# Layer 1's pieces and the norms of groups 1 to 3 moved between the two FFN products

## The chip, the cores and the metric

One Trainium2 chip, all 8 of its cores. Each core runs the same program on its own batch element of 2048 tokens and talks to no other core. The metric is the device time of the slowest core in microseconds (us).

## The reference, cut to what matters

```
x  = L0_attn_x                                   # (8, 2048, 1024), one batch element per core
xn = layernorm(x)
s  = recurrent attention(xn)                     # width 64
g  = silu(gelu(xn @ tern(W1).T + b1) @ tern(W2).T + b2)   # 1024 -> 4096 -> 1024
x  = x + s * g                                   # end of layer 0
xn = layernorm(x)                                # "ln2" below
q  = round(xn * 127 / max|xn|)                   # 8 bits per token
dt = clip(softplus(q @ Wdt), .001, 1);  b, c = q @ Wx
alpha = exp(dt * A);  prefix = cumprod(alpha)    # along the tokens
h  = prefix * cumsum(dt * b / prefix_shifted)
y  = h * tanh(c)
x  = x + y * silu(xn @ tern(weight).T)           # end of layer 1
```

All four layer weights are made ternary or three-valued first. Both cumulative operations run along the tokens, so a group of tokens needs the last column of the group before it.

## The kernel before, in words

The 2048 tokens of a core are 4 groups of 512. Activations lie feature-major: X[g] is 128 partitions x 8 chunks x 512 tokens. The order of work is written out by hand for each engine; each engine takes its instructions strictly in the order written, and semaphores join them.

TensorE (`@blk.tensor`) does these stages, and the change concerns the last five:

- FFN1 of a group (`ffn1`, L412): 32 steps p of 8 matmuls each, 128x512. ScalarE drains each step with a gelu (`gelu`, L963). Groups 2 and 3 use four PSUM banks (4 to 7), so step p waits until the gelu of step p - 4 is done.
- FFN2 of a group (`ffn2`, L431): 8 output chunks c of 4 steps r, each step 8 matmuls; its step number is p = 4c + r. Chunk c is followed by the epilogue: ScalarE's `silu` (L985, issued at the next r == 0), a small matmul `omm` (L446) with the attention's states, VectorE's `ep` (L711, a multiply and an add with x in the ring `xring`, issued at r == 2 two chunks later), ScalarE's `cast` (L991) and SyncE's store and next load of the ring (`xstore`, `xload`). `silu` of chunk i waits for `ep` of chunk i - 2 (L988: two `sgate` buffers). The eps, silus and casts of the last chunks stand behind the loop over p.
- Layer 1 of a group (`l1`, L453) is 8 pieces, one per 128 features. A piece is 4 x 8 matmuls into banks 0 to 3 (dt, b, c, gate). VectorE and ScalarE then hand it back and forth: `l1_evac` (L718: z, b, c out of PSUM, clamp), ScalarE `l_dt` (Exp, Ln), `l1_rec_a` (L733), ScalarE `l_al` (Exp), `l1_rec_b` (L739: multiply and two scans of 512 tokens), ScalarE `l_gates` (Tanh, Silu) and `l_abs`, and `l1_tail` (L750: a third scan, then y; GpSimd adds y to the output by DMA). The last matmuls of a piece (w == 3) wait for the gate of the piece before (L462).
- ln2 of a group (`ln2_at` on three engines) is spread over numbered points p: transposes of X at p = 3 to 6 with `stat2` on VectorE, `rstd2` at 7 (ScalarE, Ln and Exp), `nmr2` at 8, and then for each of 4 token tiles tt, beginning at p = 9 + 4 tt: `norm2` (two ScalarE passes), `tr_back` of the normed tile (PE, 1 later), `amax2` on VectorE, `qround` (ScalarE, 2 later), `back_x`, `quant2`, `tr_back` of the quantized tile (PE, 4 later) and `back_q` (5 later). `rho` and `rho_out` end it.

The stages in order: FFN2 of group 2 with ln2 of group 1 at its p; the pairs "piece of layer 1 of group 1, then 4 steps of FFN1 of group 3", 8 times; FFN2 of group 3 with ln2 of group 2; the 8 pieces of layer 1 of group 2 with ln2 of group 3 between them (4 points p to a piece); the 8 pieces of layer 1 of group 3. Ahead of them lie the first norm, the attention, FFN1 and FFN2 of groups 0 and 1 and layer 1 of group 0.

In the pairs, VectorE's order is the tail of the piece before and then this piece:

```
if s:
    l1_tail(g - 1, s - 1)
n = l1_evac(g - 1, s)
...
n = l1_rec_a(g - 1, s, n)
l1_rec_b(g - 1, s, n)
```

Of the kernel before, what the change touches and what calls it, by code (L numbers as in the profile page):

```python
# [24 lines left out]
DC = D // 128  # L25
J = FF // 128
G = 4
GW = S // G
TT = GW // 128
# [14 lines left out]
def build_core():  # L44
# [23 lines left out]
    with contextlib.ExitStack() as EX:  # L68
# [135 lines left out]
        TD = 20  # L204
# [51 lines left out]
            return range(TD * p // 32, TD * (p + 1) // 32)  # L256

        QS = (3, 0, 1, 0)


        @blk.sync
# [111 lines left out]
        def _(e):  # L373
# [21 lines left out]
            for n in range(32):  # L395
                a, c = n // DC, n % DC
# [106 lines left out]
            def ln2_at(g, p):  # L503
                if 3 <= p < 7:
                    tr_stat(g, p - 3)
                if p >= 10 and (p - 10) % 4 == 0 and (p - 10) // 4 < TT:
                    tr_back(g, (p - 10) // 4, False)
                if p >= 13 and (p - 13) % 4 == 0 and (p - 13) // 4 < TT:
                    tr_back(g, (p - 13) // 4, True)
                if p == 26:  # L510
                    rho(g)

            scale(wsum["w1"], 0)
# [13 lines left out]
                    ffn2(0, c, r)  # L527
            for g in range(1, G):
                for c in range(DC):
                    if c == 0:  # L530
                        omm(g - 1, 6) if g == 1 else None
                    if c == 0:
                        omm(g - 1, 7) if g == 1 else None
                    if c >= 2:
                        omm(g, c - 2)
                    for r in range(4):
                        if g == 1 and 4 * c + r == 2:
# [5 lines left out]
                for c in range(DC):  # L543
                    for w in range(4):
                        l1(g - 1, c, w)
                    if g == 3:
                        for w in range(4):
                            ln2_at(3, 4 * c + w)
                    if g < 3:
                        for r in range(4):  # L550
                            if g == 2 and c == 0 and r == 0:
                                e.wait_ge(s_xback, 16)
                            ffn1(g + 1, 4 * c + r)
            for c in range(DC):
                for w in range(4):
                    l1(3, c, w)
# [3 lines left out]
        def _(e):  # L560
# [246 lines left out]
            def back_x(g, tt):  # L807
                e.tensor_copy(X[g][:, :, tt * 128:(tt + 1) * 128], tb3(nb(g, tt)))._wait_ge(s_t2, 4 * g + tt + 1).then_inc(s_e2, 1)
# [6 lines left out]
            def ln2_at(g, p):  # L815
                if 3 <= p < 7:
                    stat2(g, p - 3)
                if p == 8:
                    nmr2(g)
                if p >= 9 and (p - 9) % 4 == 0 and (p - 9) // 4 < TT:  # L820
                    amax2(g, (p - 9) // 4)
                if p >= 11 and (p - 11) % 4 == 0 and (p - 11) // 4 < TT:
                    back_x(g, (p - 11) // 4)
                if p >= 12 and (p - 12) % 4 == 0 and (p - 12) // 4 < TT:
                    quant2(g, (p - 12) // 4)
                if p >= 14 and (p - 14) % 4 == 0 and (p - 14) // 4 < TT:
                    back_q(g, (p - 14) // 4)

            for c in range(DC):
                if c >= 2:  # L830
# [18 lines left out]
            for g in range(1, G):  # L849
                for p in range(J):  # L850
                    c, r = p // 4, p % 4
                    if g > 1 and p == 0:
                        l1_tail(g - 2, DC - 1)
# [8 lines left out]
                for s in range(DC):  # L862
                    if g < 3:
                        if s:
                            l1_tail(g - 1, s - 1)
                        n = l1_evac(g - 1, s)
                        if g == 1 and s < 6:
                            for b in range(TD + 2 * s, TD + 2 * s + 2):
                                clip(J + b)
                        n = l1_rec_a(g - 1, s, n)  # L870
                        l1_rec_b(g - 1, s, n)
                    else:
                        n = l1_evac(2, s)
                        if s:
                            l1_tail(2, s - 1)
                        ln2_at(3, 4 * s)
                        n = l1_rec_a(2, s, n)
                        ln2_at(3, 4 * s + 1)
                        l1_rec_b(2, s, n)
                        ln2_at(3, 4 * s + 2)  # L880
                        ln2_at(3, 4 * s + 3)
            for s in range(DC):
                n = l1_evac(3, s)
                if s:
# [9 lines left out]
        def _(e):  # L894
# [145 lines left out]
            def ln2_at(g, p):  # L1040
                if p == 7:
                    rstd2(g)
                if p >= 9 and (p - 9) % 4 == 0 and (p - 9) // 4 < TT:
                    norm2(g, (p - 9) // 4)
                if p >= 11 and (p - 11) % 4 == 0 and (p - 11) // 4 < TT:
                    qround(g, (p - 11) // 4)
                if p == 27:
                    rho_out(g)

            def l_dt(k, s):  # L1050
# [15 lines left out]
            for c in range(DC):  # L1066
                for i in range(4 * c, 4 * c + 2):
                    if act_abs(i):
                        absa(i)
                if c >= 1:  # L1070
                    silu(0, c - 1)
                if c >= 3:
                    cast(0, c - 3)
                for i in range(4 * c + 2, 4 * c + 4):
                    if act_abs(i):
                        absa(i)
            for g in range(1, G):
                for p in range(J):
                    c, r = p // 4, p % 4
                    if g == 1 and p == 0:  # L1080
                        silu(0, 7)
                        cast(0, 5)
                        cast(0, 6)
                        cast(0, 7)
                        e.wait_ge(s_scd, 3)
                    if r == 0 and c >= 1:
                        silu(g, c - 1)
                    ln2_at(g - 1, p)
# [9 lines left out]
                for s in range(DC):  # L1098
                    k = (g - 1) * DC + s
                    if g < 3 and s:  # L1100
                        for p in range(4 * s - 4, 4 * s):
                            gelu(g + 1, p)
                    l_dt(k, s)
                    if g == 3:
                        ln2_at(3, 4 * s)
                    if g == 1 and s < 6:
                        for b in range(TD + 2 * s, TD + 2 * s + 2):
                            tern(J + b)
                    l_al(k)
                    if g == 3:  # L1110
                        ln2_at(3, 4 * s + 1)
                    l_gates(k, s)
                    if g == 3:
                        ln2_at(3, 4 * s + 2)
                    l_abs(k)
                    if g == 3:
                        ln2_at(3, 4 * s + 3)
                if g < 3:
                    for p in range(28, 32):
                        gelu(g + 1, p)  # L1120
            for s in range(DC):
                k = 3 * DC + s
                l_dt(k, s)
# [95 lines left out]
```

## Time and profile before

| | us |
|---|---|
| median of 3 runs | 961.2 (958.9 to 963.71) |
| the profiled execution: its own time | 960.71 |
| its span on the slowest core (core 6) | 958.0 |
| spans of the 8 cores | 948.5 to 958.0 |
| TensorE, VectorE, ScalarE, GpSimd busy | 800.5, 675.7, 629.6, 107.2 |

The profile's rows are from core 6. Times are us from the first instruction; PE is TensorE's matmuls, PEld its weight loads, DVE VectorE, ACT ScalarE, POOL GpSimd, SP SyncE. In a timeline row the columns are start, duration, engine, line, operation, output and inputs, shapes, count, and in brackets the idle time of the engine before it and what ended it. Matmuls overlap, so the duration of a matmul row (7.07 for 32) is a little longer than the distance to the next (6.91).

### The profile page before, as it was taken

The page shows a single profiled execution, that of the slowest core. Times are in us where ns is not written, and L with a number is a line of the kernel's source. Part 1 is how long each engine was busy: PE and PEld are TensorE (multiplying, and loading weights), DVE is VectorE, ACT ScalarE, POOL GpSimd, SP SyncE. Part 2 cuts the span into 40 slices and gives each one's busy share as a digit, 9 for nine tenths or more (in the row PEclk, how much of TensorE's full clock was granted, in tenths as well). Part 3 has the DMA queues.
Part 4 walks back from the last instruction along what each step waited for, and adds up shares of the span by engine and source line. Part 5 has one row for each costly group of instructions (what it writes and reads, how often), then busy time and mean ns, then how long its engine had stood idle before and what let it go on. Part 6 is the DMA issues. An engine that isn't in the chain of part 4 may idle for free.

```text
span 958.0 us, 11482 instructions; the slowest of 8 cores (948.5 to 958.0 us)
## 1 busy us (share of the span) xinstructions
PE 800.5 (84%) x3798; PEld 361.3 (38%) x3798; DVE 675.7 (71%) x1098; ACT 629.6 (66%) x780; POOL 107.2 (11%) x102
## 2 busy tenths in 40 slices
PE   1576579999997999999979999999999854777861
PEld 1521134444443444443434544444444422333320
DVE  4877789744435674778865548888453888899996
ACT  3479689899444784888865447877452555756563
POOL 0033200000000000111110001211100121222222
PEclk9955579999999999999989999999999967799896
DMA  8998159289897686431130231111012101111222
GB/s 238 350 347 292 54 151 327 100 241 292 243 302 247 190 210 202 122 66 34 22 67 12 67 99 23 13 21 23 12 56 67 34 11 21 13 22 23 24 24 31
DMA packets 34553, 112.38 MB, mean 117 GB/s; under 512 B 4224, under 2 KB 4480, under 8 KB 33216
## 3 DMA queue, kind: packets, MB, share of 16 engines
q1 hardware_dynamic: 29600, 101.17, 33.8%
q0 software_dynamic: 4896, 10.49, 8.6%
q8 instruction: 31, 0.51, 0.2%
q14 instruction: 26, 0.21, 0.1%
HBM read 93.82 MB, written 17.83 MB: 117 GB/s over the span
## 4 chain that ended last, share of the span: by engine, by line
PE 41%; ACT 20%; DVE 18%; issue 10%; DMA 8%; SPq 2%; POOL 0%; DVEq 0%; ACTq 0%; POOLq 0%
PE ps L442 15%; PE ps L428 11%; PE ps L465 10%; ACT stage L961 5%; DMA outT<-xring 4%; ACT hqb L968 3%; DVE l_all L729 2%; DVE l_all L753 2%; PE ps L492 2%; DMA xtile<-x 2%; DVE l_all L761 2%; DMA stage<-l1p 2%; DVE l_all L747 1%; DVE l_all L724 1%; ACT L1058 1%
## 5 line engine op out<-in xcount | busy, mean ns | idle before, releaser
L465 PE MATMUL ps<-xslot,l1q 128*128 128x512 bf16 x1024 | 244.4, 400 | 25.1 <-ACT l_all L1061 24.9
L428 PE MATMUL ps<-xslot,w1q 128*128 128x512 bf16 x1024 | 228.2, 384 | 11.4 <-ACT hqa L968 4.1
L442 PE MATMUL ps<-hqb,w2q 128*128 128x512 bf16 x768 | 179.4, 385 | 7.3 <-ACT hqb L968 7.3
L465 PEld LDWEIGHTS ps<-xslot,l1q 128*128 128x128 fp8e4 x1024 | 103.3, 102 | 159.8 <-issue 54.0
L428 PEld LDWEIGHTS ps<-xslot,w1q 128*128 128x128 fp8e4 x1024 | 100.5, 99 | 136.5 <-issue 20.1
L1143 POOL TENSOR_TENSOR l_all<-l_all 128x512 f32<-128x512 f32 x32 | 52.4, 1638 | 588.3 <-ACT l_all L1061 561.3
L442 PEld LDWEIGHTS ps<-hqb,w2q 128*128 128x128 fp8e4 x768 | 72.8, 99 | 91.7 <-issue 17.4
L961 ACT ACTIVATE stage<-stage,scl 128x1024 int32<-128x1024 f32 x64 | 71.9, 1137 | 0.9 <-DVE scl L847 0.9
L698 DVE TENSOR_REDUCE absc<-stage 128x1 f32<-128x1024 f32 x48 | 57.8, 1211 | 13.4 <-DMA stage<-l1p 13.4
L1055 ACT ACTIVATE l_all<-l_all 128x512 f32<-128x512 f32 x32 | 20.2, 630 | 67.8 <-DVE l_all L735 67.8
L989 ACT ACTIVATE sgate<-ps,vp 128x512 f32<-128x512 f32 x32 | 21.9, 684 | 62.5 <-PE ps L442 61.5
L968 ACT ACTIVATE hqb<-ps,vp 128x512 bf16<-128x512 f32 x96 | 60.8, 688 | 1.5 <-PE ps L428 1.2
L442 PE MATMUL ps<-hqa,w2q 128*128 128x512 bf16 x256 | 56.5, 379 | 0.0
L1052 ACT ACTIVATE l_all<-l_all 128x512 f32<-128x512 f32 x32 | 20.2, 630 | 48.9 <-DVE l_all L730 48.9
L694 DVE TENSOR_SCALAR w2q<-stage 128x1024 fp8e4<-128x1024 int32 x32 | 22.2, 694 | 35.2 <-ACT stage L961 35.2
L1148 POOL DMA_DIRECT2D outT<-l_all x32 | 28.1, 878 | 165.7 <-DVE l_all L765 165.7
L380 PE MATMUL ps<-identb,xtok 128*128 128x128 bf16 x128 | 15.5, 296 | 32.9 <-ACT xtok L914 32.2
L1058 ACT ACT_TABLE_LOAD x32 | 41.1, 1283 | 0.6
L714 DVE TENSOR_TENSOR sgate<-ps,sgate 128x512 f32<-128x512 f32 x32 | 21.9, 685 | 26.6 <-PE ps L451 25.8
L716 DVE TENSOR_TENSOR xring<-sgate,xring 128x512 f32<-128x512 f32 x32 | 22.1, 692 | 25.6 <-DMA xring<-xT 24.7
L1051 ACT ACT_TABLE_LOAD x31 | 39.8, 1283 | 0.6
L694 DVE TENSOR_SCALAR l1q<-stage 128x1024 fp8e4<-128x1024 int32 x32 | 21.9, 686 | 25.3 <-ACT stage L961 25.3
(147 smaller groups left out, 1188.3 us busy)
## 6 DMA issues: line engine op xcount, KB each, us to landing
stage<-l1p SPq DMA_DIRECT2D x58, 512.0 KB, 6.8
stage<-w2p SPq DMA_DIRECT2D x53, 512.0 KB, 10.4
w1f<-w1p SPq DMA_DIRECT2D x8, 2048.0 KB, 38.7
xtile<-x SPq DMA_DIRECT2D x16, 512.0 KB, 15.9
xring<-xT SPq DMA_DIRECT2D x32, 256.0 KB, 4.7
outT<-xring SPq DMA_DIRECT2D x32, 256.0 KB, 2.5
outT<-l_all POOLq DMA_DIRECT2D x32, 256.0 KB, 4.7
xnspill<-xslot POOLq DMA_DIRECT2D x1, 1024.0 KB, 5.9
```

What stands on the lines that cost most here:

```text
L428: m = e.matmul(bank(b), w1q[p][:, c * 128:(c + 1) * 128], X[g][:, c, :], start=(c == 0), stop=(c == DC - 1))
L442: m = e.matmul(bank(4 + c % 2), w2q[j][:, c * 128:(c + 1) * 128], hq(g)[j][:], start=(T == 0), stop=(T == J - 1))
L465: m = e.matmul(bank(w), l1q[4 * c + w][:, d * 128:(d + 1) * 128], src[:, d, :], start=(d == 0), stop=(d == DC - 1))
L694: e.tensor_scalar(dst[:], stg[SLOT[tern_src(T)]].bitcast(I32)[:], 1.0, -1.0, Alu.min, Alu.max, saturate=False)._wait_ge(s_tw, T + 1).then_ ...
L698: e.tensor_reduce(absc[:, col:col + 1], stg[SLOT[key]][:], AxX, Alu.add, apply_absolute_value=True)._wait_ge(s_S[SLOT[key]], CNT[key]).the ...
L716: e.tensor_add(xr[i % 3][:], sg[i % 2][:], xr[i % 3][:])._wait_ge(s_t, i + 1).then_inc(s_x1, 1)
L961: e.activation(stg[k].bitcast(I32)[:], stg[k][:], Act.Copy, scale=wrec[nm])._wait_ge(s_S[k], CNT[key]).then_inc(s_tw, 1)
L968: e.activation(hq(g)[p][:], bank(b), Act.Gelu, bias=b1v[:, p:p + 1])._wait_ge(s_f1, q + 1).then_inc(s_gelu, 1)
L1051: e.activation(L["z"], L["z"], Act.Exp, bias=bdt[:, s:s + 1])._wait_ge(s_z, k + 1).then_inc(s_ez, 1)
L1058: e.activation(cbuf[k % 2], cbuf[k % 2], Act.Tanh, bias=bx[:, 8 + s:9 + s])._wait_ge(s_ct, k + 1).then_inc(s_tanh, 1)
L1143: e.tensor_mul(L["gt"], L["h"], L["gt"])._wait_ge(s_gate, k + 1).then_inc(s_hg, 1)
L1148: e.dma_start(out=outT[c * 128:(c + 1) * 128, g * GW:(g + 1) * GW], in_=cbuf[k % 2], accum_op=Alu.add)._wait_ge(s_y, k + 1).then_inc(s_acc ...
```

## The change

ln2 of groups 1 to 3 takes 2 points per token tile instead of 4 (`pitch`). The 8 pieces of layer 1 of group 1 go: four into FFN2 of group 2 (before steps 21, 24, 27, 30), four paired with the first half of FFN1 of group 3. ln2 of group 2 goes to the second half of FFN1 of group 3. Of layer 1 of group 2 six pieces go into FFN2 of group 3 (before steps 0, 5, 10, 16, 21, 26), and the last two carry the whole ln2 of group 3 (`N3STEP`). Layer 1 of group 3 stays as it is. In every moved piece VectorE does `l1_tail` of the piece before behind `l1_evac` instead of ahead of it.

```diff
+        LP = {1: {}, 2: {21: 0, 24: 1, 27: 2, 30: 3}, 3: {0: 0, 5: 1, 10: 2, 16: 3, 21: 4, 26: 5}}
+        N2STEP = [(3, 4), (5, 6), (7, 8)] + [(j + 6,) for j in range(3, 16)]
+        N3STEP = ((3, 4), (5, 6), (7, 8, 9, 10), (11, 12), (13, 14), tuple(range(15, 22)))
+        def pitch(g):
+            return 4 if g == 0 else 2
+        def at_tt(g, p, off):
+            q = p - 9 - off
+            return q // pitch(g) if q >= 0 and q % pitch(g) == 0 and q // pitch(g) < TT else None
...
 # @blk.tensor
-                        ln2_at(g - 1, 4 * c + r)
+                        if g < 3:
+                            ln2_at(g - 1, p)
+                        if p in LP[g]:
+                            for w in range(4):
+                                l1(g - 1, LP[g][p], w)
                         ffn2(g, c, r)
                 omm(g, 6)
                 omm(g, 7)
...
+                if g == 2:
+                    e.wait_ge(s_xback, 16)
+                    for c in range(4):
+                        for w in range(4):
+                            l1(1, 4 + c, w)
+                        for r in range(4):
+                            ffn1(3, 4 * c + r)
+                    for j in range(16):
+                        for q in N2STEP[j]:
+                            ln2_at(2, q)
+                        ffn1(3, 16 + j)
+            for s in range(2):
+                for w in range(4):
+                    l1(2, 6 + s, w)
+                for u in range(3):
+                    for q in N3STEP[3 * s + u]:
+                        ln2_at(3, q)
...
 # @blk.vector
+            def l1_piece(k):
+                g, s = k // DC, k % DC
+                n = l1_evac(g, s)
+                if s or g == 3:
+                    l1_tail((k - 1) // DC, (k - 1) % DC)
+                n = l1_rec_a(g, s, n)
+                l1_rec_b(g, s, n)
...
+                    if g < 3:
+                        ln2_at(g - 1, p)
+                    if p in LP[g]:
+                        l1_piece((g - 1) * DC + LP[g][p])
                     if r == 2 and c >= 2:
                         ep(g, c - 2)
...
+                if g == 2:
+                    for s in range(4, DC):
+                        l1_piece(DC + s)
+                    l1_tail(1, DC - 1)
+                    for j in range(16):
+                        for q in N2STEP[j]:
+                            ln2_at(2, q)
+            for s in range(2):
+                n = l1_evac(2, 6 + s)
+                l1_tail(2, 5 + s)
+                for q in N3STEP[3 * s]:
+                    ln2_at(3, q)
+                n = l1_rec_a(2, 6 + s, n)
+                for q in N3STEP[3 * s + 1]:
+                    ln2_at(3, q)
+                l1_rec_b(2, 6 + s, n)
+                for q in N3STEP[3 * s + 2]:
+                    ln2_at(3, q)
...
 # @blk.scalar
                     if r == 0 and c >= 1:
                         silu(g, c - 1)
-                    ln2_at(g - 1, p)
+                    if g < 3:
+                        ln2_at(g - 1, p)
+                    if p in LP[g]:
+                        l_piece((g - 1) * DC + LP[g][p])
                     if r == 3 and c >= 3:
                         cast(g, c - 3)
...
+                if g == 2:
+                    for s in range(4, DC):
+                        if s > 4:
+                            for p in range(4 * s - 20, 4 * s - 16):
+                                gelu(3, p)
+                        l_piece(DC + s)
+                    for p in range(12, 16):
+                        gelu(3, p)
+                    for j in range(16):
+                        for q in N2STEP[j]:
+                            ln2_at(2, q)
+                        if j:
+                            gelu(3, 15 + j)
+                    gelu(3, 31)
...
```

On ScalarE, `l_piece` is `l_dt`, `l_al`, `l_gates` and `l_abs` of one piece, and the two last pieces of group 2 have the points of `N3STEP` behind `l_dt`, behind `l_al` and behind `l_abs`.

## Rows read from the trace of the kernel before

**Rows 1.** Windows by stage: us; PE, PEld, DVE, ACT, POOL busy; clock, DMA share, GB/s
```profile
494.60:562.90 68.30, 67.11 (x368) 31.96 (x368) 29.68 (x63) 27.20 (x32) 0.87 (x1) 0.97 0.17 47
562.90:675.40 112.50, 110.67 (x512) 50.04 (x513) 91.94 (x139) 85.36 (x107) 18.85 (x15) 1.00 0.18 29
675.40:741.70 66.30, 65.07 (x369) 31.45 (x370) 29.86 (x63) 27.18 (x32) 0.88 (x1) 1.00 0.17 49
741.70:846.80 105.10, 68.80 (x329) 32.27 (x330) 88.74 (x160) 60.09 (x69) 17.28 (x12) 0.79 0.13 18
846.80:958.00 111.20, 70.81 (x289) 29.03 (x286) 99.36 (x140) 64.53 (x77) 24.73 (x20) 0.85 0.22 26
```

**Rows 2.** TensorE's waits, 494 to 960: for whom, us, times, longest
```profile
PE ps L492 <- ACT xn1tok_b L1027: 17.3, 4, 9.8
```

**Rows 3.** Chain of waits in the pairs, the matmuls of one piece
```profile
576.94 6.91 PE ps L465 x32
```

**Rows 4.** Timeline of FFN2 of group 2, two transposes with one step between them
```profile
506.20 0.61 PE L482 MATMUL ps<-identb,xslot 128*128 128x128 bf16 x8
...
508.38 0.61 PE L482 MATMUL ps<-identb,xslot 128*128 128x128 bf16 x8
```

**Rows 5.** Timeline, end of FFN2 of group 3 and the piece behind it
```profile
740.31 0.69 ACT L989 ACTIVATE sgate<-ps,vp 128x512 f32<-128x512 f32 x1 [6.13 <-PE ps L442]
...
741.25 0.37 PE L451 MATMUL ps<-states,owb 64*128 64x512 bf16 x1 [0.66 <-ACT sgate L989]
...
741.69 7.07 PE L465 MATMUL ps<-xslot,l1q 128*128 128x512 bf16 x32
...
743.62 0.75 DVE L724 SCALAR_TENSOR_TENSOR l_all<-ps,scl,rhorow 128x512 f32<-128x512 f32 x1 [0.17 <-PE ps L465]
...
747.74 0.42 DVE L730 TENSOR_SCALAR l_all<-l_all 128x512 f32<-128x512 f32 x1
```

**Rows 6.** Timeline of VectorE, a piece of group 3 up to the next
```profile
860.93 0.72 DVE L724 SCALAR_TENSOR_TENSOR l_all<-ps,scl,rhorow 128x512 f32<-128x512 f32 x1
...
863.41 0.42 DVE L730 TENSOR_SCALAR l_all<-l_all 128x512 f32<-128x512 f32 x1
...
867.34 0.48 DVE L735 TENSOR_SCALAR l_all<-l_all,sm 128x512 f32<-128x512 f32 x1
...
871.63 0.72 DVE L724 SCALAR_TENSOR_TENSOR l_all<-ps,scl,rhorow 128x512 f32<-128x512 f32 x1
```

**Rows 7.** Timeline, TensorE at the start of two FFN2 stages
```profile
494.64 7.39 PE L442 MATMUL ps<-hqb,w2q 128*128 128x512 bf16 x24 [5.51 <-ACT hqb L968]
...
675.41 5.34 PE L442 MATMUL ps<-hqb,w2q 128*128 128x512 bf16 x24 [1.77 <-ACT hqb L968]
```

**Rows 8.** Timeline, ScalarE in the pairs
```profile
659.03 2.42 ACT L968 ACTIVATE hqb<-ps,vp 128x512 bf16<-128x512 f32 x4
...
661.47 1.28 ACT L1051 ACT_TABLE_LOAD   x1
...
662.76 0.72 ACT L1051 ACTIVATE l_all<-l_all,vp 128x512 f32<-128x512 f32 x1
...
667.34 0.63 ACT L1055 ACTIVATE l_all<-l_all 128x512 f32<-128x512 f32 x1 [0.55 <-DVE l_all L735]
...
671.54 1.28 ACT L968 ACT_TABLE_LOAD   x1
```

**Rows 9.** Timeline, ln2 of group 3: a stat2 pass, a norm2, the piece behind
```profile
761.03 0.69 DVE L771 BATCH_NORM_STATS2 bst<-ps 128x6 f32<-128x512 bf16 x1
...
777.27 1.19 ACT L1023 ACTIVATE x1n_b<-ps,rs 128x1024 f32<-128x1024 bf16 x1
...
780.50 9.56 PE L465 MATMUL ps<-xslot,l1q 128*128 128x512 bf16 x32
...
789.04 0.42 DVE L730 TENSOR_SCALAR l_all<-l_all 128x512 f32<-128x512 f32 x1
```

**Rows 10.** Groups of instructions, 494.6 to 958: ln2's largest on VectorE
```profile
L789 DVE TENSOR_REDUCE amx<-x1n_b 128x1 f32<-128x1024 f32 x12 | 14.6, 1220 | 27.7 <-ACT x1n_b L1023 27.7
```

More of the change, by code:

```diff
@@ L505, in ln2_at @@
                     tr_stat(g, p - 3)
[L506 to L510, printed above, removed]
+                if at_tt(g, p, 1) is not None:
+                    tr_back(g, at_tt(g, p, 1), False)
+                if at_tt(g, p, 4) is not None:
+                    tr_back(g, at_tt(g, p, 4), True)
+                if p == 14 + 3 * pitch(g):
                     rho(g)
@@ L529, in _ @@
                 for c in range(DC):
[L530 to L533, printed above, removed]
+                    if g == 1 and c == 0:
+                        omm(0, 6)
+                        omm(0, 7)
                     if c >= 2:
@@ L536, in _ @@
                     for r in range(4):
[L537 removed]
+                        p = 4 * c + r
+                        if g == 1 and p == 2:
                             scale(scl[:, 2:5], 2)
[L539 removed]
+                        if g < 3:
[3 more added lines that the diff above has]
+                                l1(g - 1, LP[g][p], w)
                         ffn2(g, c, r)
@@ L819, in ln2_at @@
                     nmr2(g)
[L820 to L827, printed above, removed]
+                if at_tt(g, p, 0) is not None:
+                    amax2(g, at_tt(g, p, 0))
+                if at_tt(g, p, 2) is not None:
+                    back_x(g, at_tt(g, p, 2))
+                if at_tt(g, p, 3) is not None:
+                    quant2(g, at_tt(g, p, 3))
+                if at_tt(g, p, 5) is not None:
+                    back_q(g, at_tt(g, p, 5))
+            def l1_piece(k):
[5 more added lines that the diff above has]
+                l1_rec_b(g, s, n)
             for c in range(DC):
@@ L861, in _ @@
                 ep(g, 7)
-                for s in range(DC):
-                    if g < 3:
+                if g == 1:
+                    for s in range(DC):
                         if s:
-                            l1_tail(g - 1, s - 1)
-                        n = l1_evac(g - 1, s)
-                        if g == 1 and s < 6:
+                            l1_tail(0, s - 1)
+                        n = l1_evac(0, s)
+                        if s < 6:
                             for b in range(TD + 2 * s, TD + 2 * s + 2):
                                 clip(J + b)
[L870 to L881, printed above, removed]
+                        n = l1_rec_a(0, s, n)
+                        l1_rec_b(0, s, n)
+                if g == 2:
[16 more added lines that the diff above has]
+                    ln2_at(3, q)
             for s in range(DC):
@@ L1042, in ln2_at @@
                     rstd2(g)
[L1043 to L1047, printed above, removed]
+                if at_tt(g, p, 0) is not None:
+                    norm2(g, at_tt(g, p, 0))
+                if at_tt(g, p, 2) is not None:
+                    qround(g, at_tt(g, p, 2))
+                if p == 15 + 3 * pitch(g):
                     rho_out(g)
@@ L1076, in _, with l_piece @@
                         absa(i)
+            def l_piece(k):
+                s = k % DC
+                l_dt(k, s)
+                l_al(k)
+                l_gates(k, s)
+                l_abs(k)
             for g in range(1, G):
@@ L1097, in _ @@
                 cast(g, 7)
[L1098 to L1117, printed above, removed]
@@ L1118, in _ @@
-                if g < 3:
-                    for p in range(28, 32):
-                        gelu(g + 1, p)
+                if g == 1:
+                    for s in range(DC):
+                        if s:
+                            for p in range(4 * s - 4, 4 * s):
+                                gelu(2, p)
+                        l_dt(s, s)
+                        if s < 6:
+                            for b in range(TD + 2 * s, TD + 2 * s + 2):
+                                tern(J + b)
+                        l_al(s)
+                        l_gates(s, s)
+                        l_abs(s)
+                    for p in range(28, 32):
+                        gelu(2, p)
@@ L1121, in _ @@
+            for s in range(2):
+                k = 2 * DC + 6 + s
+                l_dt(k, 6 + s)
+                for q in N3STEP[3 * s]:
+                    ln2_at(3, q)
+                l_al(k)
+                for q in N3STEP[3 * s + 1]:
+                    ln2_at(3, q)
+                l_gates(k, 6 + s)
+                l_abs(k)
+                for q in N3STEP[3 * s + 2]:
+                    ln2_at(3, q)
             for s in range(DC):
```

18 lines of the change are left out of this document (6 added, 12 removed).

## The prediction

> **What bounds the kernel now.** I began with the chain of waits, which gives no single engine (TensorE, ScalarE and VectorE all hold a share), so a mean over the span says nothing and the stages have to be read one by one. The windows show five of them that the change touches [rows 1]; the 494.6 us ahead of them stay as they are. In the first three TensorE is busy for 67.1 of 68.3, 110.7 of 112.5 and 65.1 of 66.3 us at a granted clock of 0.97 to 1.00: TensorE bounds them, and VectorE idles for more than half of both FFN2 stages. In the fourth, layer 1 of group 2 with ln2 of group 3, TensorE is busy for 68.8 of 105.1 us and VectorE for 88.7; TensorE waits there for normed tiles, 17.3 us in four waits, the longest 9.8 [rows 2]. In the fifth VectorE is busy for 99.4 of 111.2. A piece of layer 1 costs TensorE 6.91 us [rows 3] and VectorE 10.7 us, from its first operation to the next piece's [rows 6]. So a piece moved under an FFN2 should trade 10.7 us or more for 6.9. The question is what waits come with it, and what ln2 of group 3 costs once only two pieces lie around it.
>
> **Stage A, FFN2 of group 2 with ln2 of group 1 and four pieces.** The base is 68.3 us [rows 1]. It gains four pieces: 4 x 6.91 = 27.6. The denser ln2: between tiles TensorE has two steps and two transposes. A step is a quarter of 6.91, 1.73; with one transpose it takes 2.18 [rows 4], so a transpose is 0.45 and a tile 4.4 us, 4.8 with the epilogue's small matmuls. A tile's chain is: norm2 2 passes of 1.19 [rows 9] and qround of like size on ScalarE, 3.6; then quant2 and its way back, 0.7. That is 4.5 us with hops, beside amax2 (1.22, [rows 10]) of the next tile. I take 0: the cover is the two steps and it is just wide enough. If it is not, each of 4 tiles pays up to 2 us.
>
> The place that costs is the end. The fourth piece stands before step 30, and on VectorE ep of chunk 5 (step 30) stands behind it; silu of chunk 7 waits for that ep, omm of chunk 7 for the silu, and TensorE's next piece stands behind omm. Counted from the piece's start: L730 starts at 6.05 (747.74 - 741.69, [rows 5]); the tail of the piece before, now behind it, ends 3.93 later; the rest of the piece takes 4.29 [rows 6]: 14.3. The two operations of ep, some 0.7 each: 15.7. silu ends at 16.4, and the next piece begins 0.7 after the silu's end (741.69 - 741.00, [rows 5]): 17.1. TensorE alone would be there at 6.91 + 3.46 + some 1.7 = 12.1. **Wait 1: 5.0 us.** TensorE then is idle for over 5 us. After an idle 5.51 us its next 24 matmuls took 7.39 us, after 1.77 us they took 5.34 [rows 7]: the first ones ran at the 1.2 GHz level. Add 2.05. A = 68.3 + 27.6 + 5.0 + 2.05 = 103.0.
>
> **Stage B, four pairs and then 16 FFN1 steps with ln2 of group 2.** TensorE: 4 x 13.82 = 55.3; 16 steps, 27.6; ten visible transposes and rho (0.9, taken as two transposes), 5.4. ScalarE closes a loop here that was open before. With the tail behind the evac, alpha's Exp of a piece waits for it, and it goes: alpha to the gelu table load 4.20; load and four gelus 3.74; load 1.29; Exp 0.76 [rows 8]; L730 to L735 with the tail between 3.93 [rows 6]; 0.54 to the next alpha. Sum 14.46 against 13.82, so each of three pairs slips by 0.64. Up to the last pair slack in the banks hides it: cost 0. But then step 16 follows step 15 with no piece between them, and it needs the gelu of step 12. Alpha of the last piece comes at 6.05 + 3.93 + 0.54 + 3 x 0.64 = 12.4 after its start, the gelu of step 12 ends at 12.4 + 4.20 + 1.28 + 0.6 = 18.5; TensorE is there at 13.8. **Wait 2: 4.8 us.** Behind it stands the norm: the last tail ends at 20.9, four stat2 (1.45 each, two passes of 0.69 [rows 9] and a small one) at 26.8, rstd, nmr, a gelu and its table load at 29.4, norm2 at 31.6. TensorE has done steps 16 to 19 at 26.4 and stands at the first tr_back. **Wait 3: 5.3 us,** and 2.05 for the clock as above. B = 55.3 + 27.6 + 5.4 + 4.8 + 5.3 + 2.05 = 100.5. In the steps behind it ScalarE has 3.6 + 1.2 us for a tile and TensorE 4.4: I take 0 for that, as wait 3 has let the gelus catch up.
>
> **Stage C, FFN2 of group 3 with six pieces.** 66.3 [rows 1] + 6 x 6.91 = 41.5, less ln2's twelve transposes and rho, 12 x 0.45 + 0.9 = 6.3: 101.5. Pieces are five or more steps apart, 6.91 + 8.65 = 15.6 us, against VectorE's 10.7 + 1.4, so silus and omms find their ep done (the tightest, silu of chunk 2 behind the piece at step 10, by about 1 us). The last piece is at step 26; its ep of chunk 5 ends at 17.1, no later than the last step. No wait. The ring's loads for chunks 6 and 7 start later, as their casts stand behind that piece on ScalarE, and put VectorE back in D, by 0.75 us as I estimate from a load behind the two operations of ep (0.7 each, like L724 in [rows 6]).
>
> **Stage D, two pieces with ln2 of group 3.** Now latency alone. From the start of the first piece: L730 at 6.8; tail 10.7; two stat2 13.6; L735 and L737, 1.1, 14.7; two stat2 17.6; multiply and scans 20.7. ScalarE: l_abs, table load, rstd 22.5; nmr; norm2 of tile 0 at 23.1. Its transpose stands ahead of the second piece on TensorE, which starts 3.23 later (780.50 - 777.27, [rows 9]): 26.3. TensorE is slow after its idling, L730 comes 8.54 after the start (789.04 - 780.50): 34.9. Tail 39.0; amax2, back_x, quant2 42.2; then on ScalarE alpha, norm2 of tile 2, qround, gates, and on VectorE tile 2, then the scans: 51.5. Tile 3 last: norm2 from 51.3, amax2 54.4, qround 55.9, quant2 57.4, transpose 58.5, rho and its copy 60.5. The first piece of group 3 starts at 60.7, again slow: 8.54 + 3.93 + 4.29 = 16.8 to the second's first operation. With the ring's delay 78.2. Before, the same two points lie 871.63 - 741.69 = 129.9 apart [rows 5, 6]. From 871.6 to the end, 86.4, nothing changes.
>
> **The sum.** Before: 68.3 + 112.5 + 66.3 + 129.9 + 86.4 = 463.4. After: 103.0 + 100.5 + 101.5 + 78.2 + 86.4 = 469.6, so + 6.2 us. In D 51.7 us are saved, and A to C cost 57.9: 41.5 of it matmuls of the six pieces, the rest the three waits and two slow starts. The profiled execution took 960.7, 0.5 under the median of 961.2: 966.9, of which I say 966.5.
>
> A rule that speaks on this: the Trainium skill (ScalarE: Activation LUTs, "Table sets: the hidden batching unit") says to batch activations by table set. By it alone the change would gain, since six pieces leave gaps with a silu whose table they share, and four leave the gelus: four loads fewer. At 1.28 us [rows 8] that would be 5 us off ScalarE. The trace puts these loads beside TensorE's matmuls in the pairs (TensorE is busy for 110.7 of 112.5), so the sum has 0 for them.
>
> **Rivals.** What a measurement of this kernel can tell from no change is about 0.5%, 4.8 us.
> *1, the waits are hidden.* VectorE and ScalarE catch up and TensorE bounds A, B and C: 12.1, no wait 2 and 3, no slow starts. That takes 5.0 + 2.05 + 4.8 + 5.3 + 2.05 = 19.2 off: -13, 948. For it: the first three stages are dense today. Against: each wait follows from an order written by hand. A half of it (one wait and the slow starts gone) gives 954 to 961. 0.22.
> *2, the tile chain of the dense ln2 does not fit.* In A, from the tile where ScalarE and VectorE together need more than TensorE's 4.8 us, each of 4 tiles of both A and B pays up to 1.5 us: + 12 at most, 975; + 6 likely, 972. For it: 4.5 against 4.8 is thin, and silu, cast and ep stand between. Against: before, the same chain caused no wait but the first tile's. 0.15.
> *3, D is shorter or the gain is taken back exactly.* If TensorE's clock holds in A, B and D (2 x 2.05 + 2.5 off the sum), the result is 960, no change. This is part of the forecast's spread.
> *Forecast:* all three waits appear, each within 2 us, 961 to 973 as its own range. 0.63.
>
> **How the numbers follow.** The range takes in rival 1's half and most of rival 2: 952 to 974. Slower by over 0.5% (above 966.0): 0.53 of the forecast's 0.63 and nearly all of rival 2, 0.46. Faster (below 956.4): most of rival 1 and a little more, 0.18. Within: 0.36.
>
> **What would show it.** Right: TensorE waiting 5 us for silu at the omm of chunk 7 of group 2; waits for gelu at step 16 and for the normed tile at step 20 of FFN1 of group 3; a piece in FFN2 of group 3 adding just 6.9; about 78 us from the first of the two last pieces of group 2 to the second of group 3, TensorE's clock low there. Wrong: VectorE reaching that ep before TensorE has done step 31; ln2 costing TensorE waits at each tile; D under 65 or over 90.

## The result, and the profile after

The changed kernel takes 966.97 us (median of 8 runs, 965.54 to 971.45), the one before 963.54 beside it (8 runs). The ratio of the means, 967.6 to 961.9 us and without one run of the kernel before (1004.98 us) in a slow state of the chip, is 1.0059 with a 95% interval of 1.0032 to 1.0085: slower by 5.7 us. The forecast was 6.2 us above its own trace and 966.5 us.

The profiled execution of the changed kernel took 971.45 us, span 969.8 on core 5, and is the slowest of the eight; its cores span 956.7 to 969.8. On core 5 the y adds of GpSimd's DMA queue took 7.2 us in the median, on six of the other cores 4.6 to 4.7. I name what comes from that below, and compare with the other cores where it matters. Over all eight runs the mean of the cores' spans is 960.5; in the profiled one it is 961.8.

The windows of the same five stages, columns as in [rows 1]:

```profile
497.13:599.77 102.64, 95.59 (x496) 44.62 (x497) 69.74 (x124) 54.05 (x65) 9.88 (x8) 0.95 0.31 37
599.77:703.41 103.64, 93.92 (x490) 45.20 (x489) 68.55 (x125) 69.54 (x86) 10.74 (x9) 0.94 0.34 29
703.41:804.09 100.68, 100.02 (x457) 44.03 (x456) 70.22 (x108) 49.95 (x63) 13.97 (x11) 1.00 0.37 35
804.09:883.23 79.14, 42.87 (x227) 22.60 (x227) 53.61 (x102) 35.93 (x41) 7.23 (x6) 0.70 0.15 26
883.23:969.80 86.57, 48.58 (x199) 20.03 (x197) 75.44 (x103) 47.95 (x57) 19.36 (x16) 0.84 0.20 25
```

The last boundary is moved: the fourth line ends at the first VectorE operation of the second piece of group 3, 871.63 in [rows 6], as in the forecast's D. They sum to 472.7 against the 463.4 before, +9.3 on this core. VectorE is busy for some 70 us in each of the first three stages, where it was busy for 30 in the FFN2 stages [rows 1], so the work did go under the matmuls. But TensorE is now idle for 7 of 102.6 and for 10 of 103.6 us, where it was idle for less than 2.

Core 5 stands apart in the fourth stage. On the other seven cores it took 76.0 to 76.4 us: their waits for the ring's loads come to 2.1 to 3.2 us where core 5 has 4.4, and their piece behind the first normed tile is up to 1 us shorter. The kernel before had two lengths of this stage too: 129.9 on cores 3, 5 and 6, and 127.0 to 127.4 on the others. The granted clock over the stage was 0.83 on the three and 0.85 to 0.86 on the five, and the four pieces behind normed tiles took longer there, as these rows of core 4 (first) and core 5 (second) show:

```profile
774.80 8.21 PE L465 MATMUL ps<-xslot,l1q 128*128 128x512 bf16 x31
...
780.02 9.57 PE L465 MATMUL ps<-xslot,l1q 128*128 128x512 bf16 x32
```

As means of the eight cores the first three stages rise from 247.3 to 306.4 us and the fourth falls from 128.2 to 76.6, +7.5 in all for this pair of executions.

TensorE's waits, 494 to 970 (for whom: us, times, longest):

```profile
PE ps L502 <- ACT xn1tok_b L1072: 27.9, 4, 18.4
PE ps L475 <- ACT l_all L1106: 20.1, 7, 3.6
PE ps L461 <- ACT sgate L1034: 7.2, 2, 6.6
PE ps L502 <- ACT xn1tok_a L1072: 6.6, 2, 6.1
PE ps L502 <- DVE qtok_b L831: 5.8, 4, 2.7
PE ps L452 <- ACT hqb L1013: 5.5, 1, 5.5
PE ps L438 <- ACT hqb L1013: 1.9, 1, 1.9
PE ps L492 <- ACT l_all L1106: 1.8, 1, 1.8
```

The first line is the last norm: 17.3 us in four waits in [rows 2], now 27.9, of which one is 18.4. The third and fourth are waits 1 and 3 of the forecast, and the last two together are wait 2. The sixth was there before [rows 7].

The first two stages, in TensorE's timeline: the end of FFN2 of group 2 with the first piece behind it, then the ends of the pairs and the first normed tile of FFN1 of group 3:

```profile
599.26 0.58 PE L461 MATMUL ps<-states,owb 64*128 64x512 bf16 x1 [6.56 <-ACT sgate L1034]
599.77 9.63 PE L475 MATMUL ps<-xslot,l1q 128*128 128x512 bf16 x32
609.24 7.07 PE L438 MATMUL ps<-xslot,w1q 128*128 128x512 bf16 x32
...
659.51 1.05 PE L492 MATMUL ps<-identb,xslot 128*128 128x128 bf16 x16 [1.75 <-ACT l_all L1106]
662.46 1.89 PE L438 MATMUL ps<-xslot,w1q 128*128 128x512 bf16 x8 [1.89 <-ACT hqb L1013]
...
676.49 1.01 PE L502 MATMUL ps<-identb,xn1tok_a 128*128 128x128 bf16 x8 [6.07 <-ACT xn1tok_a L1072]
677.29 4.99 PE L438 MATMUL ps<-xslot,w1q 128*128 128x512 bf16 x16
682.12 0.61 PE L502 MATMUL ps<-identb,xn1tok_a 128*128 128x128 bf16 x8
```

The brackets hold the idle time and what ended it. The piece behind the 6.56 us took 9.47 us to the next stage (609.24 - 599.77) where 6.91 is usual [rows 3]: a slow start of 2.56. The 16 matmuls behind the 6.07 us took 4.83 to the next transposes, where two steps take 3.46: 1.4 more, and the transposes ahead of them 0.80 for 0.45. The granted clock was 0.50 behind both waits, for 5.2 us behind the first.

### The profile page after: what moved, and what is told of

It is laid out like the page before. It is cut to its first block, busy times and chain, and to the rows that moved or that the text cites. A ratio compares the mean times of both kernels' runs of the same rounds, so it can differ in the third digit from the quotient of the medians.

```text
span 969.8 us, 11477 instructions; the slowest of 8 cores (956.7 to 969.8 us)
## 1 busy us (share of the span) xinstructions
PE 799.8 (82%) x3798; PEld 363.4 (37%) x3798; DVE 673.7 (69%) x1098; ACT 622.6 (64%) x775; POOL 105.8 (11%) x102
## 4 chain that ended last, share of the span: by engine, by line
PE 33%; ACT 22%; DVE 20%; issue 12%; DMA 11%; SPq 2%; POOL 0%; DVEq 0%; ACTq 0%; POOLq 0%
PE ps L452 13%; PE ps L438 8%; PE ps L475 8%; ACT stage L1006 5%; DMA outT<-xring 4%; ACT hqb L1013 3%; DVE l_all L779 2%; DVE l_all L787 2%; DMA xring<-xT 2%; DVE l_all L755 2%; DMA xtile<-x 2%; ACT L1103 2%; DMA stage<-l1p 2%; DMA outT<-l_all 2%; PE ps L502 1%
## 5 line engine op out<-in xcount | busy, mean ns | idle before, releaser
L475 PE MATMUL ps<-xslot,l1q 128*128 128x512 bf16 x1024 | 237.9, 393 | 21.0 <-ACT l_all L1106 20.1
L438 PE MATMUL ps<-xslot,w1q 128*128 128x512 bf16 x1024 | 231.3, 386 | 14.7 <-ACT hqb L1013 7.7
L750 DVE SCALAR_TENSOR_TENSOR l_all<-ps,scl,rhorow 128x512 f32<-128x512 f32 x32 | 23.7, 742 | 42.0 <-PE ps L475 42.0
L742 DVE TENSOR_TENSOR xring<-sgate,xring 128x512 f32<-128x512 f32 x32 | 24.3, 760 | 33.7 <-DMA xring<-xT 32.8
L1034 ACT ACTIVATE sgate<-ps,vp 128x512 f32<-128x512 f32 x32 | 21.8, 683 | 35.1 <-PE ps L452 28.4
```

What stands on the lines that cost most here:

```text
L438: m = e.matmul(bank(b), w1q[p][:, c * 128:(c + 1) * 128], X[g][:, c, :], start=(c == 0), stop=(c == DC - 1))
L475: m = e.matmul(bank(w), l1q[4 * c + w][:, d * 128:(d + 1) * 128], src[:, d, :], start=(d == 0), stop=(d == DC - 1))
L742: e.tensor_add(xr[i % 3][:], sg[i % 2][:], xr[i % 3][:])._wait_ge(s_t, i + 1).then_inc(s_x1, 1)
```

## The experiments

Ratios are to the kernel before, run on the same chip; the changed kernel stands at 1.0059. Differences between two kernels are those of the ratios, in us of some 962. e1 to e6 ran 11 to 13 times, e9 8 times, e7, e8, e10 and e11 4 to 6 times.

**e1, the last of the four pieces behind the epilogue.** In the changed kernel the piece before step 30 moves behind omm of chunk 7, on all three engines.

```diff
-        LP = {..., 2: {21: 0, 24: 1, 27: 2, 30: 3}, ...}
+        LP = {..., 2: {21: 0, 24: 1, 27: 2}, ...}
+                    for w in range(4):      # TensorE, behind omm(2, 7)
+                        l1(1, 3, w)
```

> The changed kernel, but the fourth piece in FFN2 of group 2 stands behind the epilogue of chunk 7 instead of before step 30. Theory of the three waits: the 6.6 us wait of the last small matmul for its silu and the slow start behind it (2.05) go; but two pieces now follow each other directly, so the gate matmuls of the second wait some 1.7 us and ScalarE's loop in the pairs starts 3 us later, which comes back in the wait for the gelu of step 12. Net -4 us against the changed kernel, some 963, and the wait <-sgate under 1 us. Rival (slower transfers or the denser norm cost the time, the waits only show it): no change, 967.

Measured: 964.14 us, 1.0031 [1.0014, 1.0047], 2.7 us less. Two stages together took 201.97 us (495.84 to 697.81) against 206.28. The wait for silu is 0.7. Behind it the next pieces wait for a gate instead:

```profile
599.96 3.56 PE L475 MATMUL ps<-xslot,l1q 128*128 128x512 bf16 x8 [2.12 <-ACT l_all L1108]
603.31 7.12 PE L438 MATMUL ps<-xslot,w1q 128*128 128x512 bf16 x32
```

So wait 1 does come from that piece standing ahead of silu. Of the 8.4 us that go (5.9 of wait, 2.56 of slow start) 3.7 come back here: 2.12 at the gate, and the 8 matmuls behind it take 3.35 us where 1.73 is usual.

**e2, the tail ahead of the evac in the pairs.** VectorE's order of the kernel before, for pieces 4 to 7 of group 1.

```diff
-                        l1_piece(DC + s)
+                        l1_tail(1, s - 1)
+                        n = l1_evac(1, s)
+                        n = l1_rec_a(1, s, n)
+                        l1_rec_b(1, s, n)
```

> The changed kernel, but in the four pairs VectorE does the tail of the piece before ahead of the evac, as the kernel before did. Theory: ScalarE's loop (14.46 us a pair) opens, the gelu of step 12 is there in time (the waits of 1.8 and 1.9 us at step 16 go to under 0.5), the statistics of ln2 of group 2 start some 5 us earlier, the wait for the normed tile falls from 6.1 to about 4 us. -5 us, some 962. Rival (that wait is bound by the norm alone, whatever the tail does): -1 us or none, 966 to 967.

Measured: 964.42 us, 1.0035 [1.0017, 1.0052]. From the first of these pieces to FFN2 of group 3 it takes 99.98 us (598.41 to 698.39) against 103.64. Both waits at step 16 are gone, as expected; the one for the normed tile falls from 6.07 to 5.38 only, where 4 was expected. So the slip of 0.6 us a pair with the tail behind was the cause of wait 2, and only a small part of wait 3: that one belongs, as I read it, to the last piece itself and the statistics behind it. In all 2.3 us were gained and not 5.

**e3, the second of the two last pieces ahead of the first normed tile.** TensorE's order alone.

```diff
-        N3STEP = ((3, 4), (5, 6), (7, 8, 9, 10), (11, 12), ...
+        N3STEP = ((3, 4), (5, 6), (7, 8, 9), (10, 11, 12), ...
```

> The changed kernel, but on TensorE alone the second of the two last pieces of group 2 stands ahead of the first transpose of a normed tile. Theory: its matmuls run while TensorE idled 18.4 us, so VectorE's evac comes right behind the first amax2, some 4 us earlier, and the clamp 5.4 us earlier; 79 us from the first of the two pieces to the second of group 3 become about 74; 961 to 962. Rival (the norm's own chain sets the stage): under 1 us.

Measured: 962.55 us, 1.0012 [0.9995, 1.0028]. The stage D took 72.2 us (803.57 to 875.74) for 79.1. The row of TensorE's waits for normed tiles:

```profile
PE ps L502 <- ACT xn1tok_b L1072: 18.1, 4, 5.6
```

and the second piece in TensorE's timeline:

```profile
812.49 5.13 PE L475 MATMUL ps<-xslot,l1q 128*128 128x512 bf16 x23
821.89 2.58 PE L475 MATMUL ps<-xslot,l1q 128*128 128x512 bf16 x8 [4.27 <-ACT l_all L1106]
```

The piece now starts at 812.49, 8.9 us into the stage and not 28.4, and the wait of 18.4 is gone. The 79.1 is that of core 5 alone; by the median of the cores the stage falls from 76.2 to 71.9, and these 4.3 us are the 4.5 of the whole. The largest cost in D that a run took out was a piece that needs no norm standing behind the first normed tile.

**e4, the dense norm alone.** The kernel before, with 2 points per token tile for groups 1 and 2 and nothing else of the change.

```diff
+        def pitch(g):
+            return 2 if g in (1, 2) else 4
```

> The kernel before, with one part of the change alone: ln2 of groups 1 and 2 takes two points per token tile instead of four; no piece is moved. Theory: 0, FFN2 of groups 2 and 3 keep their 68.3 and 66.3 us, since two steps just cover the chain of a tile. Rival 2 of the prediction: each of the 8 tiles waits 0.7 to 1.5 us, +6 to +12.

Measured: 962.21 us, 1.0002 [0.9985, 1.0019]. The FFN2 stages are as long as in [rows 1]:

```profile
495.18:563.75 68.57, 67.34 (x369) 31.97 (x370) 29.83 (x63) 26.85 (x32) 0.87 (x1) 0.97 0.17 47
676.20:742.58 66.38, 65.15 (x369) 31.46 (x369) 29.95 (x63) 26.86 (x32) 0.88 (x1) 1.00 0.19 49
```

The dense norm costs nothing here. In the FFN1 steps of the changed kernel, which e4 does not have, TensorE waits for the first normed tile and for none behind it: rival 2 falls.

**e5, the last norm taken apart.** On top of e3's order, ScalarE's normalizing factor (`rstd2`) and the first tile's norm2 stand only behind the second piece's Exp and Ln, VectorE's nmr behind that piece's evac, and amax2 of the first tile behind the tail after it.

```diff
-        N3STEP = ((3, 4), (5, 6), (7, 8, 9, 10), (11, 12), ...
+        N3STEP = ((3, 4), (5, 6), (), (9, 10, 11, 12), ...
+                if s:
+                    ln2_at(3, 8)        # VectorE, behind l1_evac
+                if s:
+                    ln2_at(3, 7)        # ScalarE, behind l_dt
```

> The changed kernel, but in the stage of the last two pieces of group 2 the second piece's matmuls, its evac and its Exp and Ln stand ahead of rstd, nmr and the first normed tile on all three engines (ScalarE then needs one Exp/Ln table for both). Theory: the stage is a chain through the three engines, and VectorE's evac of 3.1 us now lies beside ScalarE's rstd; the second piece's L735 comes 8 us earlier, the stage falls from 79 to about 70 us, 3 more than with the piece ahead on TensorE alone: 958 to 959. Rival (after the first tile the four tiles set the end, wherever the piece is): as with the piece ahead alone, 962.

Measured: 960.64 us, 0.9989 [0.9973, 1.0004], 6.7 us below the changed kernel where 8 was expected. Of that, e3's order alone has 4.5, so the new places of the factor and the first tile together bring some 2 us; no run parts the two. By the median of the cores the stage is 68.9 us long.

**e6, e1 and e2 together.**

> The fourth piece behind the epilogue and the tail ahead of the evac, both at once. Theory: they add up, and more, since the tail ahead of the evac also takes the 3 us of lag back that the piece behind the epilogue puts into ScalarE's loop: 8 us against the changed kernel, 958 to 959; no wait at the gate of bank 3, none for the gelu of step 12, some 4 us for the normed tile. Rival (both edits only move one wait onto the other): 962 to 963, as with either alone.

Measured: 962.05 us, 1.0001 [0.9991, 1.0012], 5.6 us less; the two single gains (2.7 and 2.3) add up, but the 8 us that all the waits of A and B are worth do not come. The waits of step 16 and of the normed tile are back at 1.6 and 6.1:

```profile
PE ps L502 <- ACT xn1tok_a L1077: 6.6, 2, 6.1
...
PE ps L475 <- DVE l_all L752: 2.7, 1, 2.7
PE ps L438 <- ACT hqb L1018: 1.6, 1, 1.6
```

**e7, e1, e2 and e5 together.**

> Those two and the reordered last norm together. Theory: the stages are independent of one another, -8 and -8: 950 to 952, about 1.1% below the kernel before. Rival (TensorE's clock or VectorE takes part of it back later): 955 to 958.

Measured: 953.61 us, 0.9915 [0.9900, 0.9930]: faster than the kernel before, by 8.2 us, with all its pieces but that of step 30 where the change put them. It missed the expected 950 to 952 by 1.6. VectorE's timeline behind FFN2 of group 2 shows what is left:

```profile
588.60 0.69 DVE L744 TENSOR_TENSOR xring<-sgate,xring 128x512 f32<-128x512 f32 x1 [2.48 <-DMA xring<-xT]
...
590.54 0.68 DVE L781 SCALAR_TENSOR_TENSOR l_all<-l_all 128x512 f32<-128x512 f32 x1
...
594.12 0.75 DVE L752 SCALAR_TENSOR_TENSOR l_all<-ps,scl,rhorow 128x512 f32<-128x512 f32 x1
...
606.62 0.74 DVE L752 SCALAR_TENSOR_TENSOR l_all<-ps,scl,rhorow 128x512 f32<-128x512 f32 x1
```

ep of chunk 6 waits 2.48 us for its ring load; then the tail of the piece before (L781, now ahead) takes 3.6; the piece's first operation comes at 594.12. The next piece's comes 12.50 later. TensorE needs 13.8 for a pair, so the lag shrinks by only 1.3 us a pair. TensorE meets it in the first two stages at the first piece behind FFN2 (waits of 1.6 and 1.3), at step 16 (1.8) and at the normed tile (6.1).

**e8, three steps of FFN1 between the pieces, and the norm later.** On top of e7, the pairs hold three steps and not four, so that eleven steps and not eight lie between the last piece and the first normed tile.

```diff
-                        for r in range(4):
-                            ffn1(3, 4 * c + r)
+                        for r in range(3 if c < 3 else 0):
+                            ffn1(3, 3 * c + r)
```

> The three fixes, and three FFN1 steps instead of four behind each of the first three pieces, so that 23 instead of 20 steps follow the last piece and ln2 of group 2 has 11 steps ahead of its first normed tile instead of 8. Theory: the wait for the normed tile (some 4 us, and the slow start behind it) has 5.2 us of matmuls put under it: -4 to -5 us more, 946 to 948. Rival (VectorE and ScalarE fall behind at 12.1 us a pair, and the wait comes back at the gelus): no gain over the three fixes.

Measured: 953.35 us, 0.9917 [0.9904, 0.9929], as e7. The two stages end after 199.14 us on the slowest core, as in e7; the medians of the cores are 197.5 and 198.7, so a little was gained there that the total does not show. The wait for the normed tile is gone, and others have taken its place:

```profile
PE ps L492 <- ACT l_all L1113: 3.7, 1, 3.7
...
PE ps L438 <- ACT hqb L1020: 1.1, 1, 1.1
...
PE ps L502 <- ACT xn1tok_a L1079: 0.5, 1, 0.5
```

12.1 us a pair is less than the 12.50 us of the chain of VectorE and ScalarE, so the lag is never made up: TensorE waits 0.25 us at the gate of each further piece, and these gates come 12.50 us apart. The rival was right. That the chain of 12.50 us is what binds is read from the two traces; no run shortened it.

**e9, ep ahead of the piece at the same step.** The changed kernel; ScalarE's cast also goes one step earlier and ahead of the piece.

```diff
+                    if r == 2 and c >= 2:
+                        ep(g, c - 2)
                     if p in LP[g]:
                         l1_piece((g - 1) * DC + LP[g][p])
-                    if r == 2 and c >= 2:
-                        ep(g, c - 2)
```

> The changed kernel, but wherever ep and a piece stand at the same step of FFN2 (step 30 of group 2, step 26 of group 3), ep goes first on VectorE, and ScalarE's cast goes one step earlier and ahead of the piece. Own theory: wait 1 (6.6 us for silu of chunk 7 of group 2) comes only from ep of chunk 5 behind the piece, so it falls to about 0.7; as in the run with that piece behind the epilogue, part of it comes back at the gates of the pairs, so the first two stages lose some 4 us. In the stage of the two last pieces of group 2 VectorE waited 2.12 and 2.26 us for ring loads, the first of which stands on SP behind the store of chunk 4, so behind this ep: the first wait falls away, the second stays in part, 2 us less. Together -6 us against the changed kernel, about 961. Rival (the ring loads and silu are hidden, the chain of the layer-1 pieces alone sets these stages): -2 us or less.

Measured: 966.22 us, 1.0042 [1.0024, 1.0059], 1.6 less and not 6: the rival was right on the total. TensorE still waits 4.7 us for silu of chunk 7. ScalarE's and TensorE's timelines say why:

```profile
594.95 1.04 ACT L1109 ACTIVATE l_all<-l_all 128x1024 f32<-128x1024 f32 x1
595.89 0.68 ACT L1034 ACTIVATE sgate<-ps,vp 128x512 f32<-128x512 f32 x1
...
596.82 0.38 PE L461 MATMUL ps<-states,owb 64*128 64x512 bf16 x1 [4.73 <-ACT sgate L1034]
```

silu starts right behind the piece's last ScalarE operation, with no idle time: ep is long done, and silu stands behind the piece in ScalarE's own queue. In the last norm's stage the ring waits fell to 0.8 us on core 4 and at most 2.0 on any other core (from 4.4 on core 5 and 2.1 to 3.2 on the others), and VectorE's first operation for its first piece came 2.1 us into the stage and not 4.8 (medians over the cores). But the clamp that closes the evac came only 1.5 us earlier, at 6.06 for 7.6, since now VectorE waits there for TensorE:

```profile
805.45 0.75 DVE L755 SCALAR_TENSOR_TENSOR l_all<-ps,scl,rhorow 128x512 f32<-128x512 f32 x1 [0.45 <-PE ps L475]
806.12 0.42 DVE L756 TENSOR_SCALAR l_all<-l_all 128x512 f32<-128x512 f32 x1
```

TensorE's matmuls of that piece start with the stage, so no earlier ep can bring the clamp nearer. The second piece's first operation came 1.0 earlier, and that of the second piece of group 3 0.4 in the median (up to 0.7 on five cores, nothing on three); that last loss I did not follow.

**e10, e9 with e2 and e5.** The piece of step 30 stays where the change put it.

> The same with the tail first in the pairs and with the last norm's whole chain around the two last pieces as in e5. Own theory: nearly as good as the run with three fixes (953.6) without moving the piece of step 30: -9 to -13 us against the changed kernel, 951 to 956; TensorE's wait for silu under 1 us. Rival (each fix only hands its wait to the gates of the pairs): 958 or more.

Measured: 952.85 us, 0.9893 [0.9878, 0.9908], 10 us faster than the kernel before and the best of all, though within the error of e11. The time is as expected, its reason is not: the 4.7 us for silu, expected under 1, are still there, and so are 5.4 for the normed tile; the longest gate wait is 3.6.

**e11, e7 with e9.**

> The run with three fixes (953.6) with ep ahead of the piece at step 26 of group 3 and casts earlier. Own theory: the 2.48 us that ep of chunk 6 waits for its ring load behind FFN2 of group 2 goes down, as the cast that releases it stands behind a piece, but its store does not; so 1 us or less in the first two stages, since the normed-tile wait of 6.1 us there comes from the last piece alone; 2 us less in the stage of the two last pieces of group 2. Together -2 to -3 us, 951. Rival (ring loads are hidden): the same as 953.6 within 1 us.

Measured: 953.01 us, 0.9898 [0.9874, 0.9921], 0.6 us in the median and 1.6 by the ratios below e7; both intervals overlap, so no verdict between them. It missed the expected 951. The wait for a ring load behind FFN2 of group 2 did fall, from 2.48 us at the ep of chunk 6 to 1.29 at that of chunk 7.

## Why the prediction came out as it did

**The sum.** +6.2 was said and +5.7 [3.1, 8.2] measured. Its terms did not all hold; some errors cancelled. By the means of the eight cores the four stages cost 7.5 us more in the two profiled executions, so that the total came out this near is in part luck.

**A, 103.0 said, 102.64 measured.** The forecast put the slow start of 2.05 into A, though it falls into the first piece behind it. With its 2.56 A is 105.2, 2.2 over. *Wait 1* was mis-sized: 5.0 said, 6.56 measured, 6.1 to 6.2 on the other cores. From the start of the last piece to the next it took 17.9 us for 17.1, and TensorE's own work was 11.35 and not 12.1: the "some 1.7" for the small matmuls was 1.0. 0.86 us of core 5's came in the piece of step 30, where VectorE waited for a slow y add:

```profile
581.86 7.07 PE L475 MATMUL ps<-xslot,l1q 128*128 128x512 bf16 x32
...
587.65 0.75 DVE L755 SCALAR_TENSOR_TENSOR l_all<-ps,scl,rhorow 128x512 f32<-128x512 f32 x1 [0.86 <-DMA outT<-l_all]
```

The step "silu of chunk 7 waits for that ep" was only half the mechanism: e9 took ep out of the way and 4.7 us stayed, as silu stands behind the whole piece on ScalarE too. I priced one queue and had two of nearly the same length. e1, which moves the piece past both, brings it to 0.7. The dense norm's 0 held (e4).

**B, 100.5 said; 103.64 - 2.56 = 101.1 measured.** The loop of 14.46 a pair was right: gelu's table loads come 14.43 and 14.44 apart,

```profile
631.46 1.28 ACT L1013 ACT_TABLE_LOAD   x1
...
645.89 1.28 ACT L1013 ACT_TABLE_LOAD   x1
...
660.33 1.28 ACT L1013 ACT_TABLE_LOAD   x1
```

*Wait 2* was 4.8 said and 1.75 + 1.89 = 3.6 measured, in two parts: the first transposes for the statistics wait for the last piece's gate, whose bank they take, and then step 16 waits for the gelu. The forecast had only the gelu. *Wait 3* was 5.3 said and 6.07 measured, with a slow start of 1.7 for the 2.05. What then remains, 1.3 us, is mostly transposes: TensorE does twelve with rho, 6.4 us in the trace, and the sum had ten, 5.4.

**C, 101.5 said, 100.68 measured.** No wait worth the name, as said: TensorE is busy for 100.02 of it. The sum was 0.8 too high. 0.49 of that is a wait for the first normed tile that the base held and that went with ln2:

```profile
695.54 0.61 PE L492 MATMUL ps<-identb,xn1tok_a 128*128 128x128 bf16 x8 [0.49 <-ACT xn1tok_a L1027]
```

**D, 78.2 said, 79.14 measured, 76.0 to 76.4 on the other seven cores.** The start was mis-sized, the rest held: on core 5 the first clamp came 8.9 us into the stage for 6.8, the second piece 28.4 (832.50 - 804.09) for 26.3, the first piece of group 3 62.7 for 60.7, and from there it took 16.4 for 16.8. So the 2.1 us of the start stayed to the end. The ring's loads, estimated at 0.75, cost VectorE 2.12 and 2.26 us at the start:

```profile
806.05 0.69 DVE L742 TENSOR_TENSOR xring<-sgate,xring 128x512 f32<-128x512 f32 x1 [2.12 <-DMA xring<-xT]
...
809.60 0.69 DVE L742 TENSOR_TENSOR xring<-sgate,xring 128x512 f32<-128x512 f32 x1 [2.26 <-DMA xring<-xT]
```

The load for chunk 6 stands in SyncE's queue behind the store of chunk 4, and that store waits for the ep behind the last piece (of chunk 4, at step 26; the forecast named chunk 5); SyncE's timeline shows the store, then the load:

```profile
800.95 0.33 SPq L335 DMA_DIRECT2D outT<-xring  x1
801.43 0.70 SPq L331 DMA_DIRECT2D xring<-xT  x1
```

The forecast had looked at the casts on ScalarE and not at the queue of SyncE. It also added its 0.75 twice, once in the 6.8 of the first L730 and once at the end, which hides a part of this. The forecast's two pieces of 8.54 us to the clamp came from core 6, one of the three cores that took longest in this stage before; on core 4 of the changed kernel it is 7.8. TensorE's clock was low, 0.70 of 2.4 GHz over the stage on core 5 and 0.73 on the others, as said. E, 86.4 said, is 86.57.

**The rivals.** Rival 1 (waits hidden) did not come: all three waits stand in the traces of all eight cores (the third 4.4 us on core 3, 6.1 on the others). Rival 2 is refuted by e4 and by the trace of B. Rival 3 would have needed TensorE at its full clock behind the waits; it ran at half of it for about 12 matmuls behind 6.6 us of idling. Behind idle times of 1.75 and 1.89 us no matmul was slow in this run, but in e1 the 8 behind 2.12 us were, and in e8 the 24 behind 2.10 were not, so the length of one idle time does not settle it.

**The rule on table sets.** ScalarE's busy time did fall, from 629.6 to 622.6 us, with 5 table loads fewer (three of gelu's, two of silu's), 1.28 us each. The Trainium skill (ScalarE: Activation LUTs, "Table sets: the hidden batching unit") advises just this batching, and the trace agrees that it saves loads; the forecast had 4. The time rose all the same, as those loads lay beside TensorE's matmuls.

**What the change is worth.** Where the pieces stand was not by itself the trouble. Stage D fell from 129.9 us to 79.1 on the slowest cores and A to C rose by more than that, 41.5 us of it matmuls. With the order inside mended (the tail first, the second piece ahead of the first normed tile, the norm's factor later, ep ahead of the piece) the same placement runs at 952.85, 1.07% faster than before. No run gave such mends to the kernel before, so the 1.07% belongs to the placement and the mends together.

## What to carry to other kernels

Work that is moved under a busy stage costs little but its own matmuls in the stage's middle and more at its edges: ask what stands behind the last moved piece in every queue (two compute engines' and the DMA issuer's here), since taking it off one queue leaves the wait of the next longest. A loop between two engines has a period of its own; when it is longer than TensorE's for the same work, the lag reappears at the first point without slack, and thinning TensorE's side (e8) moved it and gained nothing in the total. In a stage set by latency, first let the work go that needs nothing of the chain (e3: 4.5 us for one order on one engine).

## What the runs showed of the hardware that was not expected

The same y adds, 32 of 256 KB on GpSimd's DMA queue, took 7.2 us in the median on core 5 of the changed kernel's execution, 5.6 on core 4 and 4.6 to 4.7 on the other six; in an execution of e9 they took 6.8 on core 2. The page's row for core 5:

```profile
outT<-l_all POOLq DMA_DIRECT2D x32, 256.0 KB, 7.2
```

Where VectorE waits for such an add it was 0.86 us in one place and set part of wait 1; the longest such wait was 1.5 us in e9 and 1.8 in e11. On core 5 the ring's loads came late too (4.4 us of waits in D for 2.1 to 3.2 on the others). What makes one core's adds slower was not tried.
